# Two-layer graph attention in float32: where the second layer's outputs meet their row factors

## The edit

The row factors of a group are now spread over 32 columns each while rows lie on partitions (VectorE, 128x512), transposed by TensorE (`turn_out`, now of `factors`), and copied back to `factors` by ScalarE. VectorE multiplies `o_ps` by them where the outputs were weighed, into `out_t`. ScalarE copies `out_t` to `at_hi`, VectorE subtracts to make `at_lo`, both 128x512 and once for each group, and `project` reads these with no other transpose. `turn_a` is gone. The table of the second layer is laid out anew, two tasks that were split over two steps (`project` 1 and `qk` 2) are whole, one of the tiles that VectorE copies after a transpose is another (three of sixteen as before), and the row bias steps of the second layer are others.

```diff
-ROW_BIAS_STEPS = ((16, 18, 20, 31), (18, 21, 24, 31))
+ROW_BIAS_STEPS = ((16, 18, 20, 31), (17, 22, 30, 36))
...
+LAG_SUMS, LAG_KEPT, LAG_SPREAD, LAG_FULL, LAG_UPPER, LAG_LOWER = 20, 21, 25, 28, 29, 30
+A_SLOTS = 4
...
-WAYS = ("ssssadaaddadadaa", "ssssadadaadaaaaa")
+WAYS = ("ssssadaaddadadaa", "ssssadadadaaaaaa")
...
         add("qk", 3, 0, 0, 3, (9,))
         add("value", 0, 0, 1, 6, (9,))
+        add("turn_out", 2, -1, 0, 7, (1,))
         add("value", 1, 0, 2, 7, (9,))
-        add("value", 2, 0, 0, 8, (9,))
-        add("value", 3, 0, 0, 10, (9,))
-        add("turn_out", 2, -1, 0, 13, (1,))
-        add("qk", 4, 0, 1, 14, (9,))
-        add("turn_a", 0, -1, 2, 16, (1,))
-        add("qk", 5, 0, 0, 19, (9,))
-        add("turn_a", 1, -1, 1, 19, (1,))
-        add("turn_a", 2, -1, 0, 22, (1,))
-        add("project", 0, -1, 2, 22, (9,))
-        add("turn_h", 0, 1, 1, 23, (1,))
-        add("turn_a", 3, -1, 0, 24, (1,))
-        add("turn_h", 1, 1, 2, 24, (1,))
-        add("turn_h", 2, 1, 1, 26, (1,))
-        add("project", 1, -1, 2, 26, (4, 5))
+        add("qk", 4, 0, 2, 12, (9,))
+        add("value", 2, 0, 0, 14, (9,))
+        add("qk", 5, 0, 1, 16, (9,))
+        add("value", 3, 0, 2, 20, (9,))
+        add("turn_h", 0, 1, 0, 21, (1,))
+        add("project", 0, -1, 1, 22, (9,))
+        add("turn_h", 1, 1, 0, 23, (1,))
+        add("turn_out", 0, 0, 2, 23, (1,))
+        add("turn_h", 2, 1, 1, 24, (1,))
         add("turn_h", 3, 1, 0, 27, (1,))
-        add("turn_out", 0, 0, 1, 29, (1,))
-        add("qk", 0, 1, 0, 30, (9,))
-        add("qk", 1, 1, 2, 32, (9,))
-        add("project", 2, -1, 0, 35, (9,))
-        add("project", 3, -1, 1, 38, (9,))
-        add("turn_out", 1, 0, 1, 45, (1,))
-        add("qk", 2, 1, 2, 46, (5, 4))
+        add("project", 1, -1, 2, 29, (9,))
+        add("qk", 0, 1, 0, 31, (9,))
+        add("qk", 1, 1, 0, 35, (9,))
+        add("project", 2, -1, 2, 38, (9,))
+        add("turn_out", 1, 0, 0, 39, (1,))
+        add("project", 3, -1, 1, 44, (9,))
+        add("qk", 2, 1, 2, 47, (9,))
...
@@ scalar @@
-                elif kind == "turn_a":
-                    nc.scalar.activation(at_hi[:, k], m_ps[:, bank, 0:D].rearrange("p (c n) -> p c n", c=C),
-                                         ACT.Copy).then_inc(upper[kind], 1)
...
+                    at = group_of(step, g, LAG_UPPER)
+                    if at and not first:
+                        act.wait_ge(full_done, at[0].count(G, at[1] + 1))
+                        free_chunk(act, *at)
+                        nc.scalar.activation(at_hi[:, a_slot(*at)], out_t[:], ACT.Copy).then_inc(at_upper, 1)
+                    at = group_of(step, g, LAG_SPREAD)
+                    if at and not first:
+                        act.wait_ge(made["turn_out"], at[0].count(G, at[1] + 1))
+                        wait(act, full_done, at[0].count(G, at[1]))
+                        nc.scalar.activation(factors[:], m_ps[:, bank_of("turn_out", at[1]), :], ACT.Copy
+                                             ).then_inc(taken["turn_out"], 1)
                     at = group_of(step, g, LAG_COPY)
-                    if at:
+                    if at and first:
...
@@ vector @@
-                elif kind == "turn_a":
-                    nc.vector.tensor_tensor(at_lo[:, k], m_ps[:, bank, 0:D].rearrange("p (c n) -> p c n", c=C),
-                                            at_hi[:, k].bitcast(F32), ALU.subtract).then_inc(taken[kind], 1)
...
+                    def spread(x):
+                        return x.rearrange("p t h -> p (t h)").unsqueeze(2).broadcast_to([P, T * GH, HD])
                     nc.vector.scalar_tensor_tensor(
-                        out=kept[:, g.group_slot(p)].rearrange("p h t -> p (h t)"), in0=size[:].rearrange("p h t -> p (h t)"),
-                        scalar=0.0, in1=rsum[:, g.group_slot(p)].rearrange("p h t -> p (h t)"), op0=ALU.is_gt, op1=ALU.mult
-                    ).then_inc(kept_done, 1)
+                        out=factors[:].rearrange("p (n d) -> p n d", d=HD), in0=spread(size[:]), scalar=0.0,
+                        in1=spread(rsum[:, g.group_slot(p)]), op0=ALU.is_gt, op1=ALU.mult).then_inc(kept_done, 1)
...
+            def factored(g, p):
+                dve.wait_ge(weighed, g.count(G * T, (p + 1) * T))
+                dve.wait_ge(taken["turn_out"], g.count(G, p + 1))
+                wait(dve, at_lower, g.count(G, p))
+                nc.vector.tensor_tensor(out_t[:], o_ps[:], factors[:], ALU.mult).then_inc(full_done, 1)
+
+            def factored_lower(g, p):
+                dve.wait_ge(at_upper, g.count(G, p + 1))
+                free_chunk(dve, g, p)
+                nc.vector.tensor_tensor(at_lo[:, a_slot(g, p)], out_t[:], at_hi[:, a_slot(g, p)].bitcast(F32),
+                                        ALU.subtract).then_inc(at_lower, 1)
...
@@ tensor @@
-                elif kind == "turn_a":
-                    pe.wait_ge(taken["turn_out"], g.count(G, G))
-                    for c in range(C):
-                        last = nc.tensor.transpose(out[:, c * P:(c + 1) * P], attn[:, k, c * P:(c + 1) * P], ident[:])
                 elif kind == "project":
                     if part == 0:
-                        pe.wait_ge(taken["turn_a"], g.count(T, k + 1))
-                    last = three_passes(out[:, 0:D], *([x[:, k, c, :] for c in range(C)] for x in (at_hi, at_lo)),
+                        pe.wait_ge(at_lower, g.count(G, G))
+                    rows = slice(k * P, (k + 1) * P)
+                    last = three_passes(out[:, 0:D], *([x[:, a_slot(g, c), rows] for c in range(C)] for x in (at_hi, at_lo)),
                                         *([w["o"][:, c, :] for c in range(C)] for w in (w_hi, w_lo)), part, parts)
...
-                    pe.wait_ge(out_copied, g.count(G, k + 1))
+                    pe.wait_ge(out_copied if first else kept_done, g.count(G, k + 1))
                     for t in range(T):
-                        last = nc.tensor.transpose(out[:, t * P:(t + 1) * P], out_t[:, t * P:(t + 1) * P], ident[:])
+                        last = nc.tensor.transpose(out[:, t * P:(t + 1) * P], (out_t if first else factors)[:, t * P:(t + 1) * P], ident[:])
```

More of the change, by code:

```diff
@@ L198, in layer_pass @@
     moments_step = stats_steps[-1] + 1
-    tail = max(LAG_NORM, *(steps[-1] + 2 for steps, _, _, off, _ in side if off < 0)) + 1
+    tail = max(LAG_NORM, LAG_LOWER, *(steps[-1] + 2 for steps, _, _, off, _ in side if off < 0)) + 1
     names = ["q", "k", "v"] + ([] if first else ["o"])
@@ L245, in layer_pass @@
         sums = sb("sums", [P, 2, H, T])
-        rsum = sb("rsum", [P, 2, GH, T])
+        rsum = sb("rsum", [P, 2, T, GH])
         stat = sb("stat", [P, T, 6])
@@ L260, in layer_pass @@
             v_bias = sb("v_bias", [P, D])
-            attn = sb("attn", [P, T, D])
-            at_hi, at_lo = (sb(f"at_{s}", [P, T, C, P], F32R) for s in ("hi", "lo"))
+            at_hi, at_lo = (sb(f"at_{s}", [P, A_SLOTS, N], F32R) for s in ("hi", "lo"))
+            factors = sb("factors", [P, N])
             halves = sb("halves", [P, 2, T, N // 2])
             total = sb("total", [P, 2, H, T])
[L265 to L270, removed]
+            size = sb("size", [P, T, GH])
+        w_raw = {n: b.rearrange("p (c n) -> p c n", c=C)
+                 for n, b in zip(names, [b[:].rearrange("p t n -> p (t n)")[:, 0:C * D] for b in (masked, probs, x_sb)]
+                                 + ([] if first else [halves[:].rearrange("p b t n -> p (b t n)")[:, 0:C * D]]))}
         s_ps, t_ps, m_ps = (psum(n, [P, b, N]) for n, b in (("s_ps", 2), ("t_ps", T_BANKS), ("m_ps", M_BANKS)))
@@ L287, in layer_pass @@
         stat_done, mv_done, ln_steps, h_done = (sem(n) for n in ("stat_done", "mv_done", "ln_steps", "h_done"))
[L288 to L291, removed]
+        made = {k: sem(f"{k}_made") for k in ("turn_h", "qk", "value", "project", "turn_out")}
+        upper = {k: sem(f"{k}_upper") for k in ("turn_h", "qk")}
+        taken = {k: sem(f"{k}_taken") for k in ("turn_h", "qk", "value", "project", "turn_out")}
+        per = {"turn_h": T, "qk": 2 * G, "value": T, "project": T, "turn_out": G}
         if first:
@@ L296, in layer_pass @@
                 sem(n) for n in ("halved", "folded", "total_done", "size_done", "kept_done"))
+            full_done, at_upper, at_lower = sem("full_done"), sem("at_upper"), sem("at_lower")
         LN_STEPS = 9
@@ L345, in free_slot, with a_slot, free_chunk @@
             wait(eng, weighed, graph.count(G * T, T * (grp - 1 if j == 1 else grp)))
+        def a_slot(graph, p):
+            return (G * graph.c + p) % A_SLOTS
+        def free_chunk(eng, graph, p):
+            before = G * graph.c + p - A_SLOTS
+            wait(eng, made["project"], T * (before // G + 1) if before >= 0 else 0)
         def turned_out_of(eng, graph, n):
@@ L778, in out_rows @@
                     dve.wait_ge(probs_done, g.count(STEPS, (p + 1) * GT))
```

(35 more changed lines are left out.)

## The computation

```python
def _L1_gnn_ref(x, spatial_encoding, edge_encoding, Wq, Wk, Wv, bv, Wo, bo):
    ...
    bias = (spatial_encoding + edge_encoding)[:, None]
    scores = jnp.einsum('bqhd,bkhd->bhqk', q, k) * scale + bias
    row_nonzero = jnp.any(scores != 0, axis=-1, keepdims=True)
    scores = jnp.where(row_nonzero, scores, -jnp.inf)
    p = jax.nn.softmax(scores, axis=-1)
    p = jnp.nan_to_num(p)
    out = jnp.einsum('bhqk,bkhd->bqhd', p, v).reshape(b, n, h)
    return out @ Wo.T + bo
h = jnp.maximum(_layernorm(x, axis=-1), 0.0)
x = x + _L0_gnn_ref(h, adj, ...)
h = jnp.maximum(_layernorm(x, axis=-1), 0.0)
x = x + _L1_gnn_ref(h, adj, adj, ...)
```

## The kernel as it stood

| what | value |
|---|---|
| median of three runs | 2279.86 us |
| profiled execution, its own time | 2283.82 us |
| span of the profile | 2282.0 us |
| busy TensorE, VectorE, ScalarE, GpSimd | 96%, 86%, 82%, 65% of the span |
| granted TensorE clock, mean | 0.986 |

### Profiler output for the unedited kernel

How to read it: one execution, slowest core, us unless ns; L and a number is a source line. 1 busy time by engine, 2 the same in 40 slices (tenths; PEclk the granted TensorE clock), 3 DMA queues, 4 the chain that set the end, 5 groups by cost and what they waited for, 6 DMA issues and landing times.

```text
span 2282.0 us, 49623 instructions
## 1 busy us (share of the span) xinstructions
PE 2190.2 (96%) x13632; PEld 1550.0 (68%) x13632; DVE 1960.3 (86%) x5096; ACT 1875.1 (82%) x4520; POOL 1478.2 (65%) x1822
## 2 busy tenths in 40 slices
PE   6999999999999999996699999999999999999998
PEld 4666766676766666673467767777777777777765
DVE  4888988888888889885588898988889888898886
ACT  4888888888888888885488887888878888797885
POOL 5344443344344443331398898988989888898987
PEclk8999999999999999998799999999999999999999
DMA  5878888888878888875666778767786687866864
GB/s 167 212 215 227 222 242 228 219 227 228 224 217 227 224 242 227 219 203 146 187 180 180 208 206 226 192 181 214 200 228 189 182 220 194 228 180 186 227 161 143
DMA packets 237919, 469.40 MB, mean 206 GB/s; under 512 B 33872, under 2 KB 86096, under 8 KB 225360
## 3 DMA queue, kind: packets, MB, share of 16 engines
q1 hardware_dynamic: 237648, 466.23, 74.3%
HBM read 189.27 MB, written 125.83 MB: 138 GB/s over the span
## 4 chain that ended last, share of the span: by engine, by line
PE 45%; POOL 3%; DVE 2%; issue 2%; ACT 1%; SPq 0%; DMA 0%; DVEq 0%; POOLq 0%; ACTq 0%
PE m_ps L891 17%; PE t_ps L996 10%; PE s_ps L980 8%; PE o_ps L949 8%; POOL halves L553 1%; POOL halves L558 1%; PE m_ps L902 1%; PE m_ps L907 1%; DVE masked L875 1%; PE m_ps L929 1%; DVE pt L846 0%; SPq L401 0%; ACT probs L676 0%; DMA x_next<-between_dram 0%; POOL x L535 0%
## 5 line engine op out<-in xcount | busy, mean ns | idle before, releaser
L676 ACT ACTIVATE probs<-masked,neg_max 128x512 f32<-128x512 f32 x1536 | 1104.3, 720 | 218.7 <-DVE neg_max L875 210.5
L875 DVE CUSTOM_DVE_ANT_0 masked<-s_ps,bias 128x512 f32<-128x512 f32 x1536 | 1026.4, 678 | 183.8 <-PE s_ps L980 165.0
L996 PEld LDWEIGHTS t_ps<-ident,probs 128*128 128x128 f32 x4608 | 548.3, 141 | 275.6 <-issue 115.1
L996 PE MATMUL t_ps<-ident,probs 128*128 128x128 f32 x4608 | 708.5, 276 | 13.0 <-DVE pt L846 10.3
L980 PE MATMUL s_ps<-qk_stack 96*128 96x512 f32 x1536 | 687.5, 455 | 20.3 <-DVE neg_max L875 17.0
L553 POOL TENSOR_TENSOR halves<-masked 128x256 f32<-128x256 f32 x768 | 547.7, 736 | 104.2 <-DVE neg_max L875 90.4
L664 ACT ACTIVATE pt<-t_ps 128x512 f32<-128x512 f32 x768 | 452.6, 589 | 79.2 <-PE t_ps L996 72.3
L949 PE MATMUL o_ps<-pt,v_sb 128*32 128x512 f32 x3072 | 409.6, 607 | 5.7 <-DMA pt<-squares_dram 4.2
L558 POOL TENSOR_TENSOR halves<-halves 128x512 f32<-128x512 f32 (+1 forms) x384 | 387.8, 1010 | 30.1
L980 PEld LDWEIGHTS s_ps<-qk_stack 96*128 96x128 f32 x1536 | 286.3, 189 | 156.0 <-DVE neg_max L875 81.9
L676 ACT ACTIVATION_READ_ACCUMULATOR probs<-masked,neg_max 128x1 f32 x1536 | 295.0, 192 | 0.0
(11 more groups left out here) (77 smaller groups left out, 3030.4 us busy)
## 6 DMA issues: line engine op xcount, KB each, us to landing
qk_stack<-qk_parts SPq DMA_DIRECT2D x1152, 128.0 KB, 3.0
squares_dram<-pt SPq DMA_DIRECT2D x96, 1024.0 KB, 4.4
pt<-squares_dram SPq DMA_DIRECT2D x384, 256.0 KB, 5.6
bias<-in_adj_dram SPq DMA_DIRECT2D x32, 1024.0 KB, 9.7
x_next<-in_x_dram SPq DMA_DIRECT2D x64, 192.0 KB, 6.5
x<-in_x_dram SPq DMA_DIRECT2D x64, 192.0 KB, 3.0
between_dram<-x SPq DMA_DIRECT2D x64, 192.0 KB, 3.9
x_next<-between_dram SPq DMA_DIRECT2D x64, 192.0 KB, 6.5
```

Source lines behind the costliest of these rows:

```text
L676: nc.scalar.activation(probs[:, n % 4, :], masked[:, n % 4, :], ACT.Exp, bias=neg_max[:, g.slot(), u, t:t + 1], scale=-1.0, accum_out=sums ...
L875: nc.vector.tensor_tensor_reduce(out=masked[:, n % 4, :], in0=s_ps[:, n % 2, :], in1=bias[:, g.slot(), t, :], scale=negate, scalar=BIG, op ...
L996: last = nc.tensor.transpose(t_ps[:, m % T_BANKS, c * P:(c + 1) * P], probs[:, n % 4, c * P:(c + 1) * P], ident[:])
```

## Forecast, written ahead of the run

The prediction took TensorE to bound the second layer: 2280 - 23.5 (`turn_a` gone) - 1.5 (tasks no longer split) + 4 (waiting score products) is about 2259 us, with 2249 to 2272 us as the range.

## Timing with the edit

Slower: a run takes 1.5% more time than it did.

The kernel after the change took 2315.38 us (median of four runs, 2308.59 to 2317.16 us) against 2279.75 us before on the same chip: a ratio of 1.0147, 95% interval 1.0135 to 1.016. It is 35.6 us slower, where about 21 us less had been forecast, and outside the range.

What follows compares the result with a forecast made beforehand.

Steps and rivals of the forecast that it cites:

- TensorE bounds the second layer: Second layer: TensorE is busy for 149.04 of 150 us, VectorE for 134.99 us, so TensorE sets the time.
- its saved 23.5 us: Second layer, TensorE: the four `turn_a` pieces, 1.47 us a graph in the chain, go away in 16 graphs.
- The further 1.5 us: TensorE, second layer: two tasks no longer split save changes between kinds of products, estimated at 1 to 2 us.
- the wide factor operation costs 680 ns: VectorE, second layer: making the factors goes from 421 to about 680 ns, 48 times, 12 us more by durations.
- three wide subtractions what four narrow ones did: VectorE, second layer: three wide subtractions that make the lower part take about as long as four narrow ones took.
- most of VectorE's added work hides: Second layer: VectorE's added work, below 1 us a graph, mostly fits into the 5 us it waits for scores.
- 4 us to take off: Steps 4 to 7, where VectorE's work is dense: waiting score products take 4 us off the gain.
- The way to the other side: Dense VectorE steps: score products wait about 2.5 us a graph, time ends near 2296 us; chance of slower 0.08.

## Review

### Why the prediction was wrong

The forecast was 2259 us, 21 us faster; the kernel took 2315.38 us against 2279.75 us, 35.6 us slower.

**The main cause of the measured slowdown** is VectorE time that the change adds in the second layer, above all by two 128x512 operations with both inputs in SBUF, which wait for GpSimd: the spread factors take 1205 ns and the lower part `at_lo` 1051 ns on average, against 684 ns for the product of equal size that reads PSUM. With GpSimd's sums made 8 columns wide, the change cost only 12.1 us (2286.11 against 2274.03 us) in place of 35.6 us, so 23.5 us go with GpSimd's long sums. With the product written back to PSUM, and the copy and the subtraction reading it there, `at_lo` took 682 ns and the kernel 2295.63 us, 20 us less. Nearly all of the wait of `at_lo` lies at one place: of the 48 steps of a graph, one for each score tile, it is made at three, and takes 1747 ns at step 14 but 721 and 752 ns at steps 30 and 46.

**That TensorE bounds the second layer and its saved 23.5 us come back in full.** Overrated. The 23.5 us were for transposes that the change takes from TensorE. With two thirds of them left out of the kernel before, 15.7 us by the same count, the time fell by 8.6 us (5.5 to 11.2 us). Taken over to the whole, that is an estimate of 8.6 x 3 / 2 = 13 us (8 to 17 us). A busy share of 99% on TensorE did not mean that only TensorE mattered. VectorE had no more than 15 us of every 150 us free, and with two score banks each of the two waits for the other; that this is what kept the rest of the gain is argued and not shown. The further 1.5 us, for two tasks that are no longer split over two steps, stand in no row, and no run tested them.

**That the wide factor operation costs 680 ns and three wide subtractions what four narrow ones did.** This is the step that failed. The 680 ns were read off an operation with a PSUM input, and the old subtraction (556 ns for 384 columns) read PSUM too. The new ones read SBUF twice: by durations, 48 x (1205 - 421) = 37.6 us and 50.5 - 35.4 = 15.1 us were added, where 12 us and about nothing had been counted. The hint stood in the profile before: the 16-wide factor operation took 421 ns on average, from 165 to 1222 ns, and in the kernel before with thin GpSimd sums it took 169 ns. Most of it was waiting.

**That most of VectorE's added work hides, with 4 us to take off.** Wrong. Two of the three steps in which factors are made went from 2.30 to 3.38 us and from 1.68 to 3.27 us from one score tile to the next, and one of the three in which `at_lo` is made from 1.21 to 2.93 us. At the third of each kind the work did hide (2.43 to 2.22 us, and 1.21 us both times). Idle time elsewhere in the graph did not pay for the rest: a graph went from 71.73 to 73.54 us. With the wide factor operation left out beside the write to PSUM, the time fell by another 7.4 us to 2288.20 us.

**The way to the other side that the prediction named** was a wide factor operation that does not fit into dense VectorE steps and holds up score products by 2.5 us a graph, ending near 2296 us. It came about in part: such steps did grow, and the pace is 73.54 - 70.3 = 3.2 us a graph over the one hoped for. But it did not name what made the operation long, the waits for GpSimd, nor `at_lo`, whose cure alone gave 20 us. Its chance of 0.08 was too low.

**What stays open.** With VectorE's operations about as cheap as before (the sizes, the factors, the product and the split took 108 us together in the layer, before the change 101 us), the new layout took 2288.20 us. The kernel before took 2278.91 us on the same chip, so about 2266 us would follow from the 13 us above. Places do matter: two value tasks put back at their old steps made 2333.06 us out of 2295.63 us, and all new operations at the old places made 2324.72 us. But no run had a layout in which the gain appeared, so which places hold back these 22 us is not shown. Nor did a run move the added operations away from GpSimd's long ones and leave all else as it was.

### What to carry to other kernels

Before pricing a new VectorE operation from a row of equal size, look where that row's operands lie. With GpSimd 90% busy, operations with two SBUF inputs took 1.05 to 1.2 us on average where one PSUM and one SBUF input took 0.68 us, and writing the product back to PSUM cured one of the two. Then look at the mean by place, not over all: the same operation took 1.75 us where it started behind a long GpSimd operation and 0.72 us where it started first. When two engines are both near 90% or more, count a removal on one at a part of its chain time (here 8.6 of 14 us), and judge an addition on the other by the steps it lands in: 18 us less of VectorE in one operation gave about 20 us, and 28 us less in another gave 7 us.

### What the runs showed of the hardware that was not expected

- The wait does not scale with the operation: with 16 columns and two SBUF inputs the factor operation took 169 ns with GpSimd's work thin and 421 to 710 ns on average with full sums, depending on its place. Splitting one waiting operation into a waiting narrow one and a free wide one was therefore a loss (1396 against 1205 ns).
- GpSimd pays as well: its 128x256 sums took 766 ns after the change and 737 ns once neither wide VectorE operation read two SBUF inputs, and its 128x256 folds 791 and 734 ns. Its 128x512 folds took 1289 and 1287 ns: they kept their length, and VectorE waited behind them.
- VectorE can write a 128x512 product back into the PSUM bank that it reads, at 692 ns against 684 ns into SBUF.
- A sum over a last axis of length 1 served to spread 16 columns to 512 with one SBUF input: 686 ns on average and 689 ns at the longest, with GpSimd's sums at full length.
